# Edge steps one to two y tiles later on TensorE, with the changed-rows products behind the whole result product

## The edit

Eight edge steps of TensorE are moved to later places in its program: `prefix` from behind y quarter (10, 0) to (11, 2), `fill` from (11, 1) to (12, 3), `pair_rows` from (11, 3) to (13, 0), `transpose_edges` from (12, 3) to (14, 2), `project` from (13, 1) to (15, 0), `score_rows` from (14, 1) and `row_sums` from (15, 1) to places in the result product (behind blocks 2 and 9 of part 0), and `corrections` from behind block 3 of part 0 to behind block 7 of part 1. All three `changed_rows` stand behind the last block of the result product. The orders of ScalarE and VectorE are changed to match. No arithmetic is changed.

```diff
--- before.py
+++ after.py
@@ -570,20 +570,16 @@
             order = [(k, q) for q in range(3) for k in range(4)] + [(k, 3) for k in range(4)] + [(k, q) for k in range(4, NB) for q in range(4)]
             for k, q in order:
                 times_m(k, q * QUARTER, (q + 1) * QUARTER)
-                if (k, q) == (10, 0):
+                if (k, q) == (11, 2):
                     prefix()
-                elif (k, q) == (11, 1):
+                elif (k, q) == (12, 3):
                     fill()
-                elif (k, q) == (11, 3):
+                elif (k, q) == (13, 0):
                     pair_rows()
-                elif (k, q) == (12, 3):
+                elif (k, q) == (14, 2):
                     transpose_edges()
-                elif (k, q) == (13, 1):
+                elif (k, q) == (15, 0):
                     project()
-                elif (k, q) == (14, 1):
-                    score_rows()
-                elif (k, q) == (15, 1):
-                    row_sums()
 
             def product(m, blocks, cols, bank):
 
@@ -605,13 +601,17 @@
 
             parts = ((0, slice(0, D)), (1, slice(0, D // 2)), (1, slice(D // 2, D)))
             pe.wait_ge(s_ylo, NB - 3)
-            product(0, range(0, 4), parts[0][1], 0)
+            product(0, range(0, 3), parts[0][1], 0)
+            score_rows()
+            product(0, range(3, 10), parts[0][1], 0)
+            row_sums()
+            product(0, range(10, NB), parts[0][1], 0)
+            product(1, range(0, 8), parts[1][1], 1)
             corrections()
-            product(0, range(4, NB), parts[0][1], 0)
+            product(1, range(8, NB), parts[1][1], 1)
+            product(1, range(NB), parts[2][1], 2)
             changed_rows(0, parts[0][1], 0)
-            product(1, range(NB), parts[1][1], 1)
             changed_rows(1, parts[1][1], 1)
-            product(1, range(NB), parts[2][1], 2)
             changed_rows(1, parts[2][1], 2)
 
             def general_path():
@@ -795,17 +795,17 @@
                 high_v(2 * k - 10)
                 high_v(2 * k - 9)
                 high_y(k)
+            high_y(13)
             act.wait_ge(s_count, 1)
             edges_found = act.value_load(count[0:1, 0:1], min_val=0, max_val=E + OVER * EP)
             high_edges()
+            high_y(14)
             act.wait_ge(s_var0, 1)
             A.activation(dev_s[:, 1:2], mean_var_s[:, 1, 1:2], ACT.Sqrt, scale=XS ** -2, bias=eps_slot).then_inc(s_dev0, 1)
             A.activation(early[:, 0:1], ones16[:, 0:1], ACT.Exp)
-            high_y(13)
+            high_y(15)
             exponentials()
             A.activation(early[:, 1:2], ones16[:, 0:1], ACT.Sqrt)
-            high_y(14)
-            high_y(15)
             act.wait_ge(s_vars, 1)
             A.activation(dev_s[:, 0:1], mean_var_s[:, 0, 1:2], ACT.Sqrt, scale=XS ** -2, bias=eps).then_inc(s_devs, 1)
 
@@ -1204,39 +1204,40 @@
             low_y(5)
             low_w(0)
             low_y(6)
+            low_w(1)
             low_y(7)
-            pick_valid()
-            low_w(1)
-            low_y(8)
             low_v(4)
             low_v(5)
+            low_y(8)
+            low_v(6)
+            low_v(7)
             low_y(9)
+            low_v(8)
+            pick_valid()
+            low_y(10)
+            low_v(9)
+            low_y(11)
             slot_hots()
-            low_y(10)
+            low_v(10)
+            low_y(12)
             slot_indices()
-            low_v(6)
             compare_pairs()
+            low_v(11)
             dve.wait_ge(s_count, 1)
             edges_found = dve.value_load(count[0:1, 0:1], min_val=0, max_val=E + OVER * EP)
-            low_y(11)
-            low_v(7)
+            low_y(13)
+            low_v(12)
+            low_v(13)
             low_edges()
-            low_y(12)
-            low_v(8)
+            low_y(14)
             old_rows()
-            low_v(9)
-            low_v(10)
+            low_v(14)
             attention_scores()
-            low_y(13)
-            low_v(11)
+            low_v(15)
+            low_y(15)
             maxima()
             edge_values()
-            low_y(14)
-            low_v(12)
             slot_factors()
-            low_y(15)
-            for b in range(13, NB):
-                low_v(b)
             row_scales()
             slot_rows()
             row_changes()
```

## The computation

```python
def L0(x, adj, pairs, Wq, bq, Wk, bk):          # attention over the graph, 8 heads of 64
    sub, obj = pairs[:, 0], pairs[:, 1]
    q = (x[sub] @ Wq.T + bq).reshape(-1, 8, 64)
    k = (x[obj] @ Wk.T + bk).reshape(-1, 8, 64)
    att = ((q * k).sum(-1) / np.sqrt(64)).T
    scores = zeros((8, n, n)).at[:, sub, obj].set(att)
    scores = where(adj == 0, -inf, scores); scores[:, i, i] = 1e-07
    return softmax(scores, axis=2).sum(axis=0) / 8 @ x
def L1(x, A):                                   # symmetric normalised adjacency
    S = (A + A.T) * 0.5 + eye(n)
    d = S.sum(axis=1) ** -0.5
    return (A @ (d[:, None] * S * d[None, :])) @ x
x = layernorm(x + L0(x, adj, pairs, Wq, bq, Wk, bk))
x = layernorm(x + L1(x, adj))
```

## Where the time went without the edit

| | us |
|---|---|
| time, median of 3 runs (lowest, highest) | 234.14 (232.25, 234.27) |
| span of the profiled execution, slowest core (core 0) | 230.0 |
| spans of cores 1 to 7 | 226.0, 227.9, 227.1, 227.5, 225.0, 225.1, 225.6 |
| TensorE matmul busy, slowest core | 209.7 (91%) |
| VectorE busy | 135.3 (59%) |
| ScalarE busy | 107.2 (47%) |
| GpSimd busy | 118.7 (52%) |
| mean granted TensorE clock, core 0 and core 5 | 0.976, 0.988 |

### One profiled run, no edit

How to read it: one execution, slowest core, us unless ns; L and a number is a source line. 1 busy time by engine, 2 the same in 40 slices (tenths; PEclk the granted TensorE clock), 3 DMA queues, 4 the chain that set the end, 5 groups by cost and what they waited for, 6 DMA issues and landing times.

```text
span 230.0 us, 3629 instructions; the slowest of 8 cores (225.0 to 230.0 us)
## 1 busy us (share of the span) xinstructions
PE 209.7 (91%) x1307; PEld 126.5 (55%) x1307; DVE 135.3 (59%) x384; ACT 107.2 (47%) x220; POOL 118.7 (52%) x103
## 2 busy tenths in 40 slices
PE   8599999999989999999999999999098899998990
PEld 5344444444435544444446888887077657733870
DVE  1331231230396594799999996482498689696211
ACT  2264484571057565608407699999014230400011
POOL 6477887878883288888888788404003300010000
PEclk9999999999999999999999999999769999999996
DMA  5999999999999999999998999998922400001011
GB/s 109 271 269 287 299 240 301 289 271 308 314 328 295 333 326 341 329 333 329 327 314 262 287 282 349 368 218 36 144 55 60 146 26 23 23 23 31 1 48 48
DMA packets 22954, 49.69 MB, mean 216 GB/s; under 512 B 6581, under 2 KB 9266, under 8 KB 21266
## 3 DMA queue, kind: packets, MB, share of 16 engines
q1 hardware_dynamic: 19632, 48.13, 69.3%
q0 software_dynamic: 2880, 1.05, 4.4%
q10 hardware_dynamic: 418, 0.21, 0.4%
HBM read 42.46 MB, written 6.83 MB: 214 GB/s over the span
## 4 chain that ended last, share of the span: by engine, by line
POOL 48%; issue 19%; DVE 12%; PE 11%; DMA 7%; ACT 1%; ACTq 0%
POOL arena L375 47%; PE ps L595 5%; DMA arena<-adj,arena 3%; DMA arena<-shift 3%; PE ps L522 2%; PE ps L489 2%; DVE arena L1187 2%; DMA arena<-x,arena 2%; DVE arena L1089 1%; DVE arena L1166 1%; DVE arena L910 1%; ACT L806 1%; POOL arena L380 1%; DVE arena L932 1%; PE ps L495 0%
## 5 line engine op out<-in xcount | busy, mean ns | idle before, releaser
L375 POOL DMA_INDIRECT arena<-adj,arena x80 | 110.1, 1376 | 42.9 <-issue 39.4
L434 PE MATMUL ps<-arena 128*128 128x512 f16 x496 | 108.4, 379 | 0.2 <-ACT arena L686 0.2
L434 PEld LDWEIGHTS ps<-arena 128*128 128x128 fp8e4 x496 | 48.2, 98 | 57.6 <-ACT arena L686 0.7
L522 PE MATMUL ps<-arena 128*128 128x256 f16 x512 | 59.4, 278 | 0.0
L522 PEld LDWEIGHTS ps<-arena 128*128 128x128 fp8e4 x512 | 50.6, 100 | 7.9 <-issue 0.8
L686 ACT ACTIVATE arena<-arena 128x1024 fp8e4<-128x1024 f32 x30 | 31.7, 1057 | 37.4 <-DMA arena<-adjT 36.8
L1073 DVE SCALAR_TENSOR_TENSOR arena<-arena 128x1024 fp8e4<-128x1024 f32 x26 | 31.0, 1225 | 10.7 <-DMA arena<-adj 10.7
L879 DVE SCALAR_TENSOR_TENSOR arena<-arena 128x512 f16<-128x512 f32 x16 | 11.1, 694 | 29.9 <-ACT arena L695 29.9
L595 PE MATMUL ps<-arena 128*128 128x256 f16 (+1 forms) x144 | 21.5, 308 | 0.0
L595 PEld LDWEIGHTS ps<-arena 128*128 128x128 f16 x144 | 13.9, 98 | 6.7 <-issue 0.2
L747 ACT ACTIVATE arena<-ps,arena 128x256 f16<-128x256 f32 x16 | 7.2, 467 | 19.7 <-PE ps L522 19.7
(11 more groups left out here) (202 smaller groups left out, 146.5 us busy)
## 6 DMA issues: line engine op xcount, KB each, us to landing
arena<-adjT SPq DMA_DIRECT2D x30, 512.0 KB, 12.8
arena<-adj SPq DMA_DIRECT2D x13, 1024.0 KB, 15.9
arena<-x SPq DMA_DIRECT2D x16, 256.0 KB, 9.5
arena<-x SPq DMA_DIRECT2D x4, 1024.0 KB, 9.3
acc_tab<-arena SPq DMA_DIRECT2D x16, 256.0 KB
y_tab<-arena SPq DMA_DIRECT2D x16, 128.0 KB, 4.2
arena<-adj,arena POOLq DMA_INDIRECT x80
arena<-adjT SPq DMA_DIRECT2D x4, 256.0 KB, 8.6
```

Source lines behind the costliest of these rows:

```text
L375: pool.indirect_dma_start(valid[:, c:c + 1], None, adj_flat, bass.IndirectOffsetOnAxis(ap=idx[:, c:c + 1], axis=0)).then_inc(s_valid, 16)
L434: r = nc.tensor.matmul(ps[:, n % 4 if n >= 8 else n, :], adjT8[:, j, n * P:(n + 1) * P], xhl[:, j, part], start=(j == part == 0), stop=(j ...
L522: r = nc.tensor.matmul(ps[:, y_bank(k), 0:OWN], sym8[:, j, k * P:(k + 1) * P], own[:, j, part], start=(j == part == 0), stop=(j == NB - 1 ...
```

## A guess before measuring

TensorE was taken to bound the last third. Core 0 gains 10.1 - 0.6 - 1.0 - 1.5 = 7 us, but core 5 holds the slowest span near 224 us, from 230.0, so 234.1 becomes 228.0 us, range 225.3 to 231.3 us.

## Measured

Run time went down by 3.6%.

The changed kernel took 225.95 us, median of 5 runs (225.11 to 230.93), where the kernel before took 234.14 us. The ratio of the new time to the old is 0.9635, with a 95% interval of 0.9579 to 0.9691, so it is faster: by 8.2 us by the medians, by about 8.5 us by the ratio.

A forecast was written before the change was run, and what follows sets the result against it.

The forecast's parts named there:

- TensorE bounds this stage, and its waits and its slow clock are the loss: Last third of the kernel: TensorE runs back to back, losing time only where an edge step's operand is not there yet.
- the slow clock at 1.9 us: Behind core 0's prefix wait: 40 y-tile matmuls at 163 ns each instead of 114 ns, 1.9 us more.
- 0.6 us of the prefix wait stays on core 0: Prefix step, core 0: of the 6.13 us wait about 0.6 us stays behind 48 more matmuls.
- the 5.5 us of the forecast: Y tiles ahead of the prefix step: six quarters, 48 matmuls, take 5.5 us at full clock.
- Core 0 gains 7 us: Core 0, the slowest: 10.1 - 0.6 - 1.0 - 1.5 = 7 us gained.
- sum of 10.1 us of losses: Core 0: waits of 6.13 us (prefix), 0.98 us (fill), 1.13 us (changed rows), plus 1.9 us of lower clock.
- Allowance of 1 us for new waits at the slot pairs, the transposes and the projection: Later edge steps on core 0: 1 us left for new waits, taken off the gain.
- The end grows by 1.5 us: Kernel end: normalisations of rows 0 to 127 now stand behind the product, with their moments about 1.5 us.
- Core 5 gains little more than the end costs it and holds the span near 224 us: Core 5, no prefix wait: gains little more than the end's 1.5 us, span from 225.0 to perhaps 224 us.
- The time is 4.1 us above the slowest span: Whole kernel: slowest span from 230.0 to about 224 us, so time from 234.1 to about 228 us.
- The strongest way to slower, a second wait and a low clock at the transposes or the projection: Unchanged edge chain makes TensorE wait and clock down there, 6.13 + 1.9 = 8 us, ending at 236 us; slower 0.03.
- The late changed-rows products: Result product: a long stretch of product in front of the changed rows removes their 1.13 us wait on core 0.

## Looking back

### Why the prediction was right in the time, and where its steps missed

The forecast was 228.0 us, with 225.3 to 231.3 us as its range. The measured 225.95 us lies in it, close to its lower end.

The main cause of the measured gain is that TensorE no longer waits for the gathered pairs, nor runs at the lower clock behind that wait. On a core that began its y tiles at 121.5 us in both executions TensorE had waited 7.12 us at the prefix step and 2.74 us at four later steps, and 40 matmuls behind the long wait had taken 7.33 us; with the change they took 4.53 us, all waits together were 0.51 us, and the core's last matmul started 12.26 us earlier. With the prefix step alone put back to its old place the kernel took 231.7 us, so 5.8 of the 8.2 us went again by the medians, which are from two chips; by the ratios to the kernel before on the same chip, 0.9912 against 0.9635, it was 6.5 of 8.5 us. A part of that is VectorE's new order, by which even cores with early pairs waited 3.6 us at the old place. With the edge steps late, but the corrections and the changed rows ahead of the last parts of the result product, it took 227.6 us, on a chip on which the kernel before took 234.0 us and the one with the prefix step put back 231.7 us. The time fell by less than the 12 us of that core because it is that of the slowest core. In the profiled execution of the changed kernel other cores were slower for other reasons: two had begun their y tiles at 126.7 and 128.1 us, and one still waited 3.61 us for its pairs.

Point by point:

- **TensorE bounds this stage, and its waits and its slow clock are the loss: right.** On core 0 the prefix wait went from 6.13 to 0.47 us, the fill and changed-rows waits vanished, and 6.53 us for 40 matmuls became 4.53 us. The forecast priced the slow clock at 1.9 us; it was 2.0 us here and 2.80 us on core 2, and 1.4 to 2.8 us behind the other waits of 3.4 us or more at the prefix step.
- **0.6 us of the prefix wait stays on core 0: near, but in part by luck.** The 48 matmuls put in front of the step took 5.24 us and not the 5.5 us of the forecast, which divided a group's time by its count; with all else equal 0.9 us would have stayed. But the y tiles of core 0 began 2.4 us later in this execution (126.7 and 124.3 us) and its picking began 2.0 us later (165.83 and 163.85 us), and the difference took the rest.
- **Core 0 gains 7 us: too low.** Its span fell by 230.0 - 221.3 = 8.7 us although its y tiles had begun 2.4 us later. The forecast's sum of 10.1 us of losses left out two waits of core 0, 1.10 us at the transposes and 0.45 us at the corrections, of which 0.27 us stayed, and it took off 1.5 us for the end, which cost nothing.
- **Allowance of 1 us for new waits at the slot pairs, the transposes and the projection: right in kind, too large.** Core 0 waited 0.26 us at the slot pairs and 0.27 us at the transposes. Two cores waited 0.2 us at the projection.
- **The end grows by 1.5 us: wrong as a net size.** From the last matmul's start to the issue of the last store core 0 took 225.73 - 223.40 = 2.33 us before and 218.22 - 214.78 = 3.44 us after, so the arithmetic grew by 1.1 us. But the span ended 230.0 - 225.73 = 4.3 us after that issue before, and 221.3 - 218.22 = 3.1 us after it with the change. The two cancel; the forecast had priced only the first.
- **Core 5 gains little more than the end costs it and holds the span near 224 us: wrong in its reason.** Its span was 225.0 us in the profiled execution before, but 215.2 us after, and 214.9 to 217.6 us in the other four runs. In that one execution it had started its y tiles 3.4 us later than in the one after (125.1 and 121.7 us) and lost another 3 us on the way through them. A lag of one execution is not one of the core: in 19 runs of the kernel before on another chip the span of core 5 went from 220.1 to 232.5 us. That the slowest span came out at 223.3 to 224.1 us, as forecast, is luck: it was held by core 4, core 2 and core 1 in turn, and why is not shown, as these executions have no trace.
- **The time is 4.1 us above the slowest span: wrong.** The forecast set a median of 234.14 us against one execution's span of 230.0 us, and carried the difference over to 224 + 4 = 228 us. In every run made since, whose time and spans are of the same execution, the time is 1.7 to 1.9 us above the slowest span (225.15 and 223.4, 225.95 and 224.1, 225.11 and 223.3 for the changed kernel). With 1.8 us the forecast span gives 225.8 us, which is what was measured. These are the 2 us by which the forecast was too high. Put the other way, the profiled execution before was a quick one: in 32 later runs of that kernel the slowest span had a median of 232.2 us and was below 230.0 us once. So the slowest span fell by about 8 us and not by the 6 us of the forecast.
- **The strongest way to slower, a second wait and a low clock at the transposes or the projection: did not come.** The places do work as a set, though: with only the prefix step moved, by four quarters, the fill waited 5.64 us on core 0 and the time stayed (ratio 1.0045, 0.9996 to 1.0093), and with only VectorE's order changed the prefix step waited 2.9 to 10.4 us and the time stayed too (1.0019, 0.9973 to 1.0064).
- **The late changed-rows products: a small share.** Put alone into the kernel before they gave 233.55 us against 233.57 us. They take away a wait of 1.13 us on each core; what they bring to the time is not settled.

The speed of the matmuls at full clock can be read from the changed kernel's rows. There 40 matmuls of 256 columns took 4.53 us, the last one of them 0.27 us, so their starts are (4.53 - 0.27) / 39 = 109 ns apart. The Trainium skill's page "TensorE: Matmul & The Clock Gate", section "Wait — 56ns, not 53.3ns?", gives N / 2.4 GHz + about 2.5 ns when warm, 109 ns for 256 columns, and N / 1.2 GHz, 213 ns, when cold; this trace agrees with the first. Fully at the cold level 40 starts would be 8.5 us by that page, an estimate, and the 7.33 us of core 2 lie below it, as its mean granted clock of 0.61 says.

### What to carry to other kernels

When an engine that runs its program in order waits at one step of a side chain, list the whole chain to its last consumer and move all consumers together, each behind as much independent work as the chain needs; moving one of them, or the work of the helper engine alone, only moved the wait here. List every wait of the chain, the short ones too, and price the clock that falls behind a long wait along with the wait itself. In a time that is the slowest of several cores, compare cores with an equal start, take a lag of one core in one execution for chance until a second execution shows it, and set a time only against the span of the same execution.

### What the runs showed that was not expected

**The last store lands sooner when its forerunners are close.** In four kernels the two stores of rows 0 to 127 were issued 6 us ahead of the last two: the one before, that with VectorE's order changed alone, that with the prefix step moved alone, and that with the edge steps late and the changed rows ahead of the last part of the result product. The slowest of the four output stores took 3.1 to 4.4 us to land there on 31 of 32 cores (2.3 us on one), 3.5 to 4.2 us in the kernel before. In three kernels all four were issued within 2 us: the changed one, that with the prefix step put back (two executions), and the kernel before with only the changed rows last. There it took 2.6 to 3.3 us on all cores. As the last of these differs from the kernel before in nothing but the place of the changed rows, the later edge steps are not what shortens the landing. These are the output stores of core 0 before and after, in order of issue; the last line is the time to landing:

```profile
L333 SPq DMA_DIRECT2D out<-arena x1: 338/338/338, 219.4 to 219.4; - x1
...
L337 SPq DMA_DIRECT2D out<-arena x1: 332/332/332, 225.6 to 225.6; - x1
L857 ACTq DMA_DIRECT2D out<-arena x1: 363/363/363, 225.7 to 225.7; - x1
...
DMA to landing us min/median/max: 1.7/1.8/3.8
```

```profile
L333 SPq DMA_DIRECT2D out<-arena x1: 338/338/338, 216.6 to 216.6; - x1
...
L857 ACTq DMA_DIRECT2D out<-arena x1: 364/364/364, 218.2 to 218.2; - x1
...
DMA to landing us min/median/max: 1.9/2.3/2.6
```

Whether the pause itself or something else that it goes with makes the late store slow was not tried.

**What the clock cost behind a wait did not go by the wait's length alone.** Behind the waits of up to 2.6 us at the prefix step the matmuls ran at full speed: in the changed kernel core 4 waited 1.29 us there and its next 40 matmuls took 4.53 us at a granted clock of 1.00. Between 2.8 and 3.1 us it went both ways. With VectorE's order changed alone cores 5 and 1 both waited 2.92 us; on core 5 the 40 matmuls took 4.53 us, and these are the lines of core 1:

```profile
175.03 0.24 PE L455 MATMUL ps<-arena 125*125 125x8 f16 x1 [2.92 <-DVE arena L913]
...
175.23 5.94 PE L522 MATMUL ps<-arena 128*128 128x256 f16 x40
```

At the fill it was no different. In the kernel before core 1 waited 3.09 us there and its next 16 matmuls took 2.79 us, where 1.91 us is full speed, and on core 7 they took 2.57 us behind a wait of 1.94 us; with only the changed rows last a core waited 3.08 us there and lost nothing. Behind every wait of 3.4 us or more at the prefix step the matmuls were slower, by 1.4 to 2.8 us where 40 or 88 of them followed, but not in the order of the waits: 40 took 7.17 us behind 3.43 us, 6.19 us behind 3.61 us, 7.33 us behind 7.12 us and 6.22 us behind 10.38 us. These are the rows of core 6 of the changed kernel, with its wait of 3.61 us; the granted clock was 1.00 within the wait and had a mean of 0.72 behind it:

```profile
164.90:168.50 3.60, 0.00 (x0) 1.00 0.63 173
168.50:174.70 6.20, 6.20 (x45) 0.72 0.13 42
```

What decides the cost of a given wait is not shown by these runs.

**The pairs' arrival differs by over 6 us between the cores of one execution.** In the kernel before VectorE began to pick at 157.5 us on core 5, without a wait for the pairs, and at 163.85 us on core 0, after 6.25 us of waiting for them. The changed place suits most cores, but one core of the changed kernel still waited 3.61 us there.
